# Values of a context by contractions of 128, 128 and 32 rows in a cross-attention kernel on eight cores

**Trace summary.** How to read it: one execution, slowest core, us unless ns; L and a number is a source line. 1 busy time by engine, 2 the same in 40 slices (tenths; PEclk the granted TensorE clock), 3 DMA queues, 4 the chain that set the end, 5 groups by cost and what they waited for, 6 DMA issues and landing times.

```text
span 231.8 us, 8745 instructions; the slowest of 8 cores (231.2 to 231.8 us)
## 1 busy us (share of the span) xinstructions
PE 218.3 (94%) x3796; PEld 200.7 (87%) x3796; DVE 175.5 (76%) x366; ACT 158.0 (68%) x281; POOL 86.4 (37%) x94
## 2 busy tenths in 40 slices
PE   7799999999999999999999999979999999999891
PEld 7688998999998999999999799869889989788780
DVE  2757988578779868858968945757889387978985
ACT  2568987788677678687867868499458618816481
POOL 2018858626443230641544220407046032031352
PEclk9999999999999999999999999999999999999997
DMA  6679333034005000000000000000000000000002
GB/s 134 114 227 253 83 121 68 4 91 141 3 8 180 3 3 0 6 0 4 4 3 3 3 3 0 3 3 3 0 3 4 0 3 1 3 0 25 3 13 59
DMA packets 5768, 9.16 MB, mean 39 GB/s; under 512 B 1473, under 2 KB 3521, under 8 KB 5730
## 3 DMA queue, kind: packets, MB, share of 16 engines
q1 hardware_dynamic: 5730, 8.60, 14.0%
HBM read 8.07 MB, written 0.52 MB: 37 GB/s over the span
## 4 chain that ended last, share of the span: by engine, by line
PE 76%; DVE 14%; issue 5%; ACT 3%; POOL 1%; POOLq 0%; DVEq 0%; ACTq 0%
PE ps_ring L255 13%; PE ps_ring L256 11%; PE ps_ring L257 11%; PE ps_ring L706 10%; PE ps_o L669 7%; PE ps_ring L638 6%; PE ps_s L612 5%; PE ps_ring L566 3%; PE ps_s L627 2%; PE ps_o L518 2%; DVE smax L1108 2%; PE ps_ring L535 2%; PE ps_ring L542 2%; DVE prob L1115 1%; DVE qk L935 1%
## 5 line engine op out<-in xcount | busy, mean ns | idle before, releaser
L1249 POOL TENSOR_TENSOR prob<-prob,ssum 128x1024 f32<-128x1024 f32 (+1 forms) x24 | 38.7, 1616 | 82.8 <-DVE ssum L1122 82.8
L824 ACT ACTIVATE qk<-ps_ring 128x512 f32<-128x512 f32 (+1 forms) x73 | 43.2, 594 | 17.5 <-PE ps_ring L257 15.2
L824 ACT ACTIVATE vt<-ps_ring 128x512 f32<-128x512 f32 x48 | 27.8, 595 | 3.0 <-PE ps_ring L257 1.7
L854 ACT ACTIVATE prob<-prob 128x1024 f32<-128x1024 f32 (+1 forms) x24 | 22.0, 916 | 11.0 <-DVE prob L1115 10.9
L1108 DVE TENSOR_REDUCE smax<-ps_s 128x16 f32<-128x1024 f32 (+1 forms) x24 | 25.0, 1042 | 4.5 <-PE ps_s L612 3.2
L1120 DVE TENSOR_REDUCE ssum<-prob 128x16 f32<-128x1024 f32 (+1 forms) x24 | 24.7, 1030 | 4.8 <-ACT prob L854 4.8
L1115 DVE TENSOR_TENSOR prob<-ps_s,smax 128x1024 f32<-128x1024 f32 (+1 forms) x24 | 25.1, 1045 | 0.7
L1014 DVE TENSOR_TENSOR ot_lo<-ps_o,ot_hi 128x512 fp32r<-128x512 f32 x32 | 20.5, 681 | 2.1 <-ACT ot_hi L824 2.0
L638 PE MATMUL ps_ring<-ident,prob 128*128 128x128 f32 x160 | 21.5, 273 | 0.0
L255 PE MATMUL ps_ring<-xt_hi,w_self_lo 128*128 128x256 f32 x64 | 19.1, 299 | 2.1 <-DVE xt_lo L958 1.1
L824 ACT ACTIVATE ot_hi<-ps_o 128x512 fp32r<-128x512 f32 x32 | 17.3, 595 | 4.2 <-PE ps_o L669 4.1
(11 more groups left out here) (147 smaller groups left out, 637.6 us busy)
## 6 DMA issues: line engine op xcount, KB each, us to landing
wo_raw<-in_wo SPq DMA_DIRECT2D x2, 512.0 KB, 6.9
raw_a<-in_wqk SPq DMA_DIRECT2D x3, 256.0 KB, 5.9
raw_a<-in_wv SPq DMA_DIRECT2D x1, 512.0 KB, 6.4
raw_b<-in_wq SPq DMA_DIRECT2D x1, 512.0 KB, 6.5
raw_a<-in_wq SPq DMA_DIRECT2D x1, 512.0 KB, 4.6
raw_b<-in_w_geglu SPq DMA_DIRECT2D x1, 512.0 KB, 4.6
raw_b<-in_wo SPq DMA_DIRECT2D x1, 512.0 KB, 5.5
kt<-in_ctx SPq DMA_DIRECT2D x1, 384.0 KB, 7.0
```

Of the source, the lines that this page charges most:

```text
L824: return act.activation(dst, src, ACT.Copy)
L1249: pool.tensor_tensor(p, p, ssum[:, u % 2, 0:a.heads].unsqueeze(2).to_broadcast([P, a.heads, SEQ]), ALU.mult).then_inc(prob_ready, 1)
```

**Starting point.**

| | before |
|---|---|
| three runs, us | 233.14, 235.09, 259.44 (median 235.09) |
| profiled execution, us | 233.62, span 231.8 on the slowest core (231.2 to 231.8) |
| TensorE matmuls, busy | 218.3 us, 94% |
| VectorE, ScalarE, GpSimd busy | 175.5 us (76%), 158.0 us (68%), 86.4 us (37%) |
| mean granted TensorE clock | 0.993 to 0.999 |
| TensorE busy, 90 to 118 us and 160 to 175 us | 28.00 of 28 us, 14.50 of 15 us |
| TensorE busy, 185 to 225 us | 38.07 of 40 us |

**Computes.**

```python
# x: (128, 64, 128), ctx_768: (128, 64, 96)
# L0: D = 128, H = 16, DH = 64, FF = 512
x = cross_attention(layer_norm(x, ln1), layer_norm(x, ln1), wq1, wk1, wv1, wo1, bo1) + x
x = cross_attention(layer_norm(x, ln2), ctx_768, wq2, wk2, wv2, wo2, bo2) + x
x = geglu_ffn(layer_norm(x, ln3), w_geglu, b_geglu, w_ffout, b_ffout) + x
# cross_attention: q = x @ wq.T; k, v = ctx @ wk.T, ctx @ wv.T
#                  softmax(q k^T * 64**-0.5) v, heads joined, @ wo.T + bo
# L1: H = 8 heads of 128, keys and values from ctx_768
Q, K, V = x @ Wq, ctx_768 @ Wk, ctx_768 @ Wv
out = softmax(masked(Q K^T / sqrt(128))) V, heads joined, @ Wo + x
return layernorm(out) * gamma + beta
```

**Patch.** The three 96-row contractions of a value block have 288 rows together. The new `paired_values` does them as 128 + 128 + 32 rows. Rows 96 to 127 of the high tiles take 32 rows of the low ones, a middle pair of tiles (`ct_mid`, `values_mid`, in the place of the first layer's output weights) takes 128 rows, and the last 32 rows lie at partitions 64 to 95 for one half of the columns and 96 to 127 for the other. The rows are moved by twelve transfers from SBUF to SBUF that GpSimd issues in `pack`. It acts on steps 5 to 10 and on the first unit of step 11; step 4 and the last unit keep three contractions of 96. The order of TensorE's work in these steps changes with it: both value blocks stand together, and in late steps both queries follow the feed-forward's matmuls.

In the last layer, all four groups now add the residual by identity matmuls into PSUM and have ScalarE copy the upper half out, where before the first two groups used four VectorE additions. Its query copies go to ScalarE for all blocks but the second; in the first layer's first group ScalarE takes blocks 0, 1, 3, 5 and 7, where it took 0, 2, 4, 6 and 7.

```diff
@@ -169,6 +164,11 @@
 def projected(v, p):
     return v - 1 if p == 1 and SELF.first <= v - 1 < LAST.first else None
+def paired(v):
+    return attn(v) is not None and attn(v).ctx and v > CROSS.first
 def value_uses(u):
...
@@ -195,7 +195,9 @@
     if f is not None:
         ffn = [("up", f, 0), ("up", f, 1)] if p == 1 else [("ffn_head", f)]
     if late(v):
-        uses = q[0:1] + ffn + q[1:2] if p == 1 else val + q + ffn
+        uses = ffn + q if p == 1 else val + q + ffn
+    elif paired(v):
+        uses = q[2:3] + val + ffn + q[3:4]
     elif p == 1:
         uses = q[2:3] + val[0:1] + ffn + q[3:4] + val[1:2]
     else:
...
@@ -241,9 +243,9 @@
     if use[0] == "query":
         if attn(use[1]) is LAST:
-            return use[2] == 0 or use[2] >= 2 and ffn_group(use[1] - 1) is None or use[1] == LAST.first and use[2] == 1
-        return use[2] % 2 == 0 or use[1] > 0 or use[2] == 7
+            return use[2] != 1
+        return use[2] in (0, 1, 3, 5, 7) or use[1] > 0
     if use[0] == "turn":
         return not narrow(use[1]) or use[2] == 0 or use[1] == 2 * LAST.first - 3
...
@@ -341,6 +344,16 @@
                 at += k * n
             return found
+        ct_mid = wo_t["self"][0][:].rearrange("p k n -> p (k n)")
+        values_mid = wo_t["self"][1]
+        def values_parts(a):
+            if a is LAST:
+                return fold_vo
+            return [w[:, PART["v"]:PART["v"] + 8, :] for w in w_split["cross"]]
         raw_self = raw_a[:, :].rearrange("p (k n) -> p k n", k=24)
         raw_cross = raw_b[:, :].rearrange("p (k n) -> p k n", k=24)
         wq_last, wk_last, wv_last = views(raw_a, (P, 8, P), (P, 8, CD), (P, 8, CD))
...
@@ -406,7 +420,7 @@
         def odd_total(g, tiles):
-            return 2 * (g + 1 - (NG - 1) + tiles[0])
+            return 2 * (g + tiles[0])
         def tokens(v, batch, n):
             return slice(group(v) * TOK + batch * SEQ, group(v) * TOK + (batch + n) * SEQ)
...
@@ -654,6 +668,31 @@
                 w = [w[0:a.kw, PART["v"] + 4 * h:PART["v"] + 4 * h + 4, :] for w in w_split[a.name]] if a.narrow else \
                     [w[0:a.kw, 4 * h:4 * h + 4, :] for w in fold_vo]
                 matmul3(pe, ring_bank(use)[:, :], keys, [x_.rearrange("e k d -> e (k d)") for x_ in w]).then_inc(ring_done, 1)
+            def paired_values(u):
+                v, p = divmod(u, 2)
+                a = attn(v)
+                if v == CROSS.first + 1:
+                    pe.wait_ge(ctx_packed, 16 * 4)
+                    pe.wait_ge(values_packed, 16 * 4)
+                if u == 2 * LAST.first:
+                    pe.wait_ge(last_packed, 16 * 4)
+                hi, lo = values_parts(a)
+                at = tokens(v, 2 * p, 2)
+                def half(w, h):
+                    return w[:, 4 * h:4 * h + 4, :].rearrange("e k d -> e (k d)")
+                for h in range(2):
+                    use = ("value", u, h)
+                    ring_empty(pe, use)
+                    pe.matmul(ring_bank(use)[:, :], ct[0][:, at], half(hi, h), start=True, stop=False)
+                    pe.matmul(ring_bank(use)[:, :], ct_mid[:, at], half(values_mid, h), start=False, stop=False)
+                for h, w in ((0, hi), (1, lo)):
+                    rows = slice(64 + 32 * h, 96 + 32 * h)
+                    pe.matmul(ring_bank(("value", u, h))[:, :], ct[1][rows, at], half(w[rows, :, :], h), start=False, stop=True)\
+                        .then_inc(ring_done, 1)
             def heads_out(u):
...
@@ -677,18 +716,18 @@
                     wait(pe, resid_done, group(v))
                 if u == UNITS - 1:
                     pe.wait_ge(shifted, UNITS)
-                if joined(v):
-                    for e in range(2):
-                        part = slice(64 * e, 64 * e + 64)
-                        pe.matmul(last_bank(u)[0:64, e * HALF + p * D:e * HALF + (p + 1) * D], ident[part, part],
-                                  x[part, group(v) * TPG + p, :], start=True, stop=False)
+                for e in range(2):
+                    part = slice(64 * e, 64 * e + 64)
+                    pe.matmul(last_bank(u)[0:64, e * HALF + p * D:e * HALF + (p + 1) * D], ident[part, part],
+                              x[part, group(v) * TPG + p, :], start=True, stop=False)
                 for m in range(4):
                     for e in range(2):
                         for c in range(2):
                             part, h, at = slice(64 * e, 64 * e + 64), 2 * m + c, (2 * m + c) * SEQ
                             mm = pe.matmul(last_bank(u)[64 * c:64 * c + 64, e * HALF + p * D:e * HALF + (p + 1) * D],
                                            pt[part, u % 2, at:at + SEQ], vt[part, u % 2, h * D:(h + 1) * D],
-                                           start=(m == 0 and (c == 1 or not joined(v))), stop=(m == 3))
+                                           start=(m == 0 and c == 1), stop=(m == 3))
                             if m == 3:
                                 mm.then_inc(pv_done, 1)
...
@@ -728,12 +767,13 @@
                         if late(v):
                             if p == 0 and attn(v + 1) is LAST:
                                 head(("head", v + 1))
-                            if p == 1:
+                            if p == 1 and v == LAST_STEP:
                                 for use in value_uses(u):
                                     values(use)
-                                    if v == LAST_STEP:
-                                        turn(("turn", u - 1 + use[2], 0))
+                                    turn(("turn", u - 1 + use[2], 0))
+                            elif p == 1 and paired(v):
+                                paired_values(u)
                         else:
                             for use in q[0:2]:
                                 queries(use)
...
@@ -750,22 +790,21 @@
                             for use in turns(w):
                                 turn(use)
                     if late(v):
-                        if p == 0:
-                            for use in value_uses(u):
-                                values(use)
-                        for use in q[0:1]:
-                            queries(use)
+                        if p == 0 and paired(v):
+                            paired_values(u)
                         if ffn:
                             gate_or_up(("up", f, 0))
                             gate_or_up(("up", f, 1))
-                        for use in q[1:2]:
+                        for use in q:
                             queries(use)
                         if p == 0 and f is not None:
                             head(("ffn_head", f))
                     else:
                         for use in q[2:3]:
                             queries(use)
-                        if unit_attn(u):
+                        if paired(v):
+                            paired_values(u)
+                        elif unit_attn(u):
                             values(("value", u, 0))
                         if p == 0 and f is not None:
                             head(("ffn_head", f))
...
@@ -774,7 +813,7 @@
                             gate_or_up(("up", f, 1))
                         for use in q[3:4]:
                             queries(use)
-                        if unit_attn(u):
+                        if unit_attn(u) and not paired(v):
                             values(("value", u, 1))
                     if p == 1 and attn(v + 2) in (SELF, CROSS):
                         head(("head", v + 2))
...
@@ -904,7 +943,7 @@
                     if not gated:
                         for w in scored(v, s):
                             exps(w)
-                    if (v, s) == (LAST_STEP, 1):
+                    if s == 1 and LAST.first < v <= LAST_STEP:
                         odd_heads(v - 1, range(TPG))
                     if (v, s) == (LAST_STEP + 1, 2):
                         for m in TAIL_NORMS:
...
@@ -1028,24 +1067,11 @@
                 ring_read(dve, [("down", g)])
                 at = tiles[0] * D
                 bank = last_bank(2 * v + tiles[-1] if n < TPG else 2 * v)
-                if joined(v):
-                    for e in range(2):
-                        dst = flat(orow[64 * e:64 * e + 64, g, tiles[0]:tiles[0] + n, :])
-                        dve.wait_ge(odd_copied, odd_total(g, tiles) + e + 1)
-                        ins = dve.tensor_tensor(dst, bank[0:64, e * HALF + at:e * HALF + at + n * D], dst, ALU.add)
-                    ins.then_inc(resid_done, 1)
-                    return
-                for c in range(2):
-                    for e in range(2):
-                        rows = slice(64 * e, 64 * e + 64)
-                        dst = flat(orow[rows, g, tiles[0]:tiles[0] + n, :])
-                        ins = dve.tensor_tensor(dst, bank[64 * c:64 * c + 64, e * HALF + at:e * HALF + at + n * D],
```

(40 more changed lines are left out.)

**Estimate beforehand.** TensorE, 94% busy, was taken to bound the kernel where the change acts. A gain of 3.4 us against waits of 1.5 and 4 us gave +2.1 us on about 234 us: 236.0 us, range 231.5 to 239.5.

**After the run.** Slower: a run takes 5.6% more time than it did.

| | before | after |
|---|---|---|
| median, us | 233.75 (233.14 to 259.44, 5 runs) | 246.60 (246.35 to 246.89, 5 runs) |
| ratio | | 1.0558, 95% interval 1.0524 to 1.0593 |
| span of the profiled execution, us | 231.8 | 244.8 |
| TensorE busy | 218.3 us | 227.2 us |
| spans of the cores, us | 231.2 to 231.8 | 239.9 to 244.8 |

The account below looks back on a forecast made before the run.

Parts of the forecast that it names:

- The direction: Whole kernel: slower by 2.1 us, at 236.0 us; chances 0.09 faster, 0.78 within 2%, 0.13 slower.
- The waits: TensorE waits for late GpSimd transfers: about 1.5 us at the second layer's second group, about 4 us at the last layer.
- one term: Last layer: TensorE stands about 4 us for two transfers, 512 KB together, issued behind GpSimd's pow ending at 171.15 us.
- the other: Second layer's second group: transfers of 1 MB can start at 105.3 us, values wanted at 109.48: about 1.5 us more.
- What a wait costs: At both transfer waits: only the waits themselves were charged, 1.5 and 4 us, with no term for the clock.
- The saving by fewer contractions: Values of thirteen units, second and last layers: overlapping 32-row pairs leave five slots of six, saving 13 x 0.23 = 3.0 us.
- The last layer's copies and additions: Last layer: 0.9 us saved as one pair of additions into orow goes; eight added identity matmuls take back about 0.5 us.
- The transfers themselves and the new order: Changed value steps: no cost entered for the new order, nor for the transfers beyond TensorE's waits of 1.5 and 4 us.

**Why the prediction was wrong.**

The prediction was 236.0 us, 2.1 us slower; the kernel takes 246.60 us, 12.9 us slower than 233.75. The direction and the places of the waits were right; the size was missed, by one cost that was left out and one saving that was a cost.

The main cause of the measured outcome is that the transfers which pack the value operands land after TensorE wants them, and that TensorE's clock falls to half after each of the two waits. With the same transfers issued a few microseconds earlier, ahead of other work of GpSimd, the kernel took 235.09 us: 11.5 of the 12.9 us are gone.

- **The waits.** The prediction read that GpSimd could issue the last layer's transfers only at about the time when TensorE wants the values, and the second layer's some 4 us ahead of need, and put 4 and 1.5 us on the waits. They were 3.3 and 2.2 us, 5.6 us against 5.5. The mechanism of this step was right, and it came from asking when the issuing engine gets to its transfers, not only how long they are. That the sum is so close is partly luck, for one term was 0.7 us too high and the other 0.7 us too low: GpSimd began 0.9 us before TensorE stood for the last layer's transfers, and the four of the second layer took 6.5 us from the first issue to the last landing, where the prediction had 5.7.
- **What a wait costs.** This is the step whose failure weighs most. The prediction counted a wait as its own length. After the first wait TensorE's granted clock was 0.57 on average over 7.9 us, after the second 0.50 over 6.6 us (0.50 is 1.2 instead of 2.4 GHz), with TensorE busy. With matmuls of no use put into the waits, so that TensorE never stood idle, the clock stayed at 1.00 on all cores and the kernel took 241.72 us, 4.9 us less than 246.60, though these matmuls overran the waits by 0.9 us; so the half clock cost 5.8 us. The run with early transfers gives 5.9 us (11.5 less the 5.6 of the waits), and the spans of the profiled executions give 6.5 and 6.6 us. In one execution, six of eight cores lost the clock after the wait of 2.2 us and two did not, and these two, whose clock was also low for less time after the second wait, were done at 239.9 and 240.2 us instead of 242.8 to 244.8. The kernel's time is that of its slowest core, and all five runs lie between 246.35 and 246.89 us. The Trainium skill says in "TensorE: Matmul & The Clock Gate", section "What's actually happening": the throttled state is the default, and activity releases it. The traces agree: after the second wait the clock came back from 0.50 to 0.99 while TensorE was busy.
- **The saving by fewer contractions.** The prediction took a pair of overlapping 32-row matmuls as one slot of 0.23 us, so that thirteen units would save 3.0 us. With early transfers, the kernel with the pairs took 235.09 us and the one with six contractions of 96 rows 232.94 us, so the pairs cost 2.1 us, 5.1 us away from the forecast and nearly as much as the half clock. They do overlap, but their weights are loaded late, and the full matmul behind them and its follower start late: in the unit that was read, 1.66 us from the first value matmul to the second one after the values, against 1.53; in all thirteen units 1.8 us. Besides, the two blocks end together, and a wait for ScalarE's copy grew from 0.8 to 1.3 us. "TensorEngine Tiling (Array Packing)", section "Key Properties", of the Trainium skill states that changing the tiling mode drains TensorE; the gaps of about 0.1 us before and 0.2 us after the pair that was read agree with it, though no run here tells a drain from another cause of the gaps.
- **The last layer's copies and additions.** The prediction put 0.4 us on them, and alone they made the kernel 1.1 us faster (232.32 us against 233.38). The waits of TensorE from 183 us on, which were 0.8, 0.6 and 0.5 us, shrank to one of 0.3 us; the prediction had counted only the one of 0.6 us. Two earlier waits shrank by 0.2 us each.
- **The transfers themselves and the new order.** The prediction put nothing on them. The kernel with early transfers and six contractions is 0.6 us slower than the last layer's part alone (232.94 against 232.32). In the traces this stands in one place, between 139 and 149 us, where the first waits 0.8 us for ScalarE's copy of a value block and the other does not. That points to the new order, with both value blocks together, and not to the twelve transfers.
- **What stays open.** No run put the order back alone, nor were the copies and the additions of the last layer's part separated. Why the clock fell on six cores and not on two after the same wait is not shown.

By medians the parts are -1.1 us (last layer), +0.6 (new order, transfers) and +2.1 (pairs), which lead from 233.38 us, the kernel before as measured along with the experiments, to the 235.09 us of the kernel with early transfers. These three add up by the way they were taken. The check is in the rest: 5.6 us of waits and the 5.8 us of half clock from the run with the filled waits are 11.4 us, and the changed kernel is 11.5 us above 235.09.

**What to carry to other kernels.**

Before data are moved by a transfer for TensorE, find in the trace when the issuing engine reaches that place in its order and when TensorE wants the data. Transfers of 256 KB within SBUF took 3.0 to 4.9 us each here, and TensorE could use a group of two or four only 4.2 and 6.6 us after the first was issued. Issue them earlier if the order allows it: here that gave back 11.5 us. Where TensorE is otherwise hardly ever idle, price waits like those seen here, of 2.2 and 3.3 us, at twice their length, since the clock that fell cost about as much again (5.8 us for 5.6 us of waits). Matmuls in the waits kept the clock up here; that work with a use of its own can stand there, if it needs no new data, was not tried. Rows saved in a contraction count only if the matmuls stay of one shape: price each change between full and small tiles by a row of the trace before counting the slots that it saves.

**What the runs showed of the hardware.**

- A wait of 2.2 us was enough for the granted clock to fall on six of eight cores, and not on the two others, in the same execution; after the wait of 3.3 us it fell on all, for 6.6 us on some and for less on others (mean over 11 us 0.69 and 0.84). With TensorE kept busy through both places it stayed at 1.00 on all eight.
- A transfer of 256 KB from SBUF to SBUF in GpSimd's queue took 3.0 to 4.9 us from issue to landing, with two or four issued in a row, and GpSimd was busy for 0.52 to 0.61 us with the issue of each.
- A pair of matmuls of 32 rows and 512 columns in two row groups runs as one, but among full matmuls it takes 0.36 us more than a single slot of 0.23 us. From the first value matmul to the second one after the values, five slots would give 1.30 us (the 1.53 us of six slots less 0.23); four slots and the pair took 1.66.
